# A decoder layer on eight cores: GpSimd's first low half placed behind the normalised rows, and 22 dummy products moved ahead of the transposes

**Profiler page.** One profiled execution on the slowest core, in us unless ns is written; L12 is line 12 of the kernel. 1 busy time (PEld: TensorE's weight loads), 2 busy tenths in 40 slices (PEclk: granted clock), 3 DMA queues, 4 the chain that ended last, 5 costly groups with the idle time before them and its releaser, 6 DMA issues.

```text
span 253.8 us, 6126 instructions; the slowest of 8 cores (250.9 to 253.8 us)
## 1 busy us (share of the span) xinstructions
PE 235.2 (93%) x2595; PEld 195.7 (77%) x2595; DVE 146.1 (58%) x291; ACT 113.5 (45%) x180; POOL 151.5 (60%) x82
## 2 busy tenths in 40 slices
PE   1679999999999999999999999999999999989994
PEld 1669998878888767678899887788776767868783
DVE  2673755766668764245654554756765327999422
ACT  2364352347564644423267717776666562010000
POOL 5179844175499940304339999889988995050500
PEclk9979999999999999999999999999999999999999
DMA  7999615951222020007990259222207020000022
GB/s 130 315 323 323 231 46 177 308 163 48 86 83 85 3 85 1 3 0 179 312 322 20 51 199 331 85 85 83 86 3 252 0 85 0 3 0 0 0 85 83
DMA packets 9119, 29.66 MB, mean 117 GB/s; under 512 B 1146, under 2 KB 1540, under 8 KB 9092
## 3 DMA queue, kind: packets, MB, share of 16 engines
q1 hardware_dynamic: 8496, 28.22, 34.8%
q10 hardware_dynamic: 596, 1.05, 1.2%
HBM read 28.22 MB, written 1.05 MB: 115 GB/s over the span
## 4 chain that ended last, share of the span: by engine, by line
PE 75%; DVE 11%; ACT 5%; issue 3%; DMA 3%; POOL 1%; SPq 0%; DVEq 0%; ACTq 0%
PE acc L845 12%; PE acc L1021 10%; PE acc L847 10%; PE acc L846 10%; PE heads L1006 6%; PE heads L961 6%; PE heads L847 3%; PE heads L845 3%; PE heads L846 3%; DMA xres<-in_x 3%; DVE mx L772 2%; ACT probs_a L542 2%; PE heads L874 2%; ACT probs_b L542 2%; PE heads L935 1%
## 5 line engine op out<-in xcount | busy, mean ns | idle before, releaser
L363 POOL TENSOR_TENSOR w_lo<-w_raw,w_hi 128x1024 fp32r<-128x1024 f32 x43 | 102.8, 2410 | 65.7 <-ACT w_hi L502 65.7
L502 ACT ACTIVATE w_hi<-w_raw 128x1024 fp32r<-128x1024 f32 x43 | 44.3, 1058 | 2.8 <-POOL w_raw L453 1.8
L772 DVE TENSOR_REDUCE mx<-heads 128x4 fp32r<-128x1024 f32 (+1 forms) x32 | 33.5, 1088 | 17.6 <-PE heads L961 9.5
L845 PE MATMUL acc<-ht_hi,w_hi 128*128 128x256 f32 x144 | 43.3, 301 | 0.0
L846 PE MATMUL acc<-ht_hi,w_lo 128*128 128x256 f32 x144 | 40.6, 282 | 0.0
L847 PE MATMUL acc<-ht_lo,w_hi 128*128 128x256 f32 x144 | 40.6, 282 | 0.0
L845 PEld LDWEIGHTS acc<-ht_hi,w_hi 128*128 128x128 f32 x144 | 27.3, 190 | 4.4 <-issue 3.2
L846 PEld LDWEIGHTS acc<-ht_hi,w_lo 128*128 128x128 f32 x144 | 27.4, 190 | 0.2
L847 PEld LDWEIGHTS acc<-ht_lo,w_hi 128*128 128x128 f32 x144 | 27.4, 190 | 0.0
L542 ACT ACTIVATE probs_a<-heads 128x1024 f32<-128x1024 f32 (+1 forms) x16 | 13.8, 916 | 18.8 <-PE heads L1012 13.1
L542 ACT ACTIVATE probs_b<-heads 128x1024 f32<-128x1024 f32 (+1 forms) x16 | 13.8, 916 | 11.1 <-PE heads L1012 7.6
(11 more groups left out here) (213 smaller groups left out, 491.2 us busy)
## 6 DMA issues: line engine op xcount, KB each, us to landing
w_raw<-in_chunks SPq DMA_DIRECT2D x43, 512.0 KB, 6.2
xres<-in_x SPq DMA_DIRECT2D x4, 256.0 KB, 5.6
c_raw_lo<-in_ctx SPq DMA_DIRECT2D x2, 512.0 KB, 8.5
out_x<-xres ACTq DMA_DIRECT2D x4, 256.0 KB, 2.6
bo_sb<-in_bo SPq DMA_DIRECT2D x1, 512.0 KB, 7.2
c_raw_hi<-in_chunks SPq DMA_DIRECT2D x1, 512.0 KB, 6.9
c_raw_lo<-in_chunks SPq DMA_DIRECT2D x1, 512.0 KB, 7.7
h_raw_hi<-in_chunks SPq DMA_DIRECT2D x1, 512.0 KB, 5.7
```

What stands on the lines that cost most here:

```text
L363: tensor_tensor(lo, raw_place(c), hi.bitcast(FP32), ALU.subtract).then_inc(lo_split[PLACE[c]], 1)
L502: return nc.scalar.activation(dst, src, ACT.Copy)
L772: nc.vector.reduce_max(mx[n % 2][:, qt, :].rearrange("p (g d) -> p g d", d=HD)[:, :, 0], by_block_of_heads[:, :, qt, 0:nk], AX.X).then_inc ...
L845: high = nc.tensor.matmul(dst, left[0], right[0], start=first, stop=False)
```

**Old kernel.**

- time, three runs: 254.27 us median, 254.15 to 255.12
- the profiled execution: 255.72 us; its slowest core (core 1) has a span of 253.8 us
- spans of the 8 cores: 250.9 to 253.8 us
- busy on core 1: PE 235.2 us (93%), DVE 146.1, ACT 113.5, GpSimd 151.5

**Computes.**

```python
def _layernorm(x, axis=-1, eps=1e-05):
    m = jnp.mean(x, axis=axis, keepdims=True)
    v = jnp.var(x, axis=axis, keepdims=True)
    return (x - m) / jnp.sqrt(v + eps)

def reference(x, ctx_4096, ...):          # x: (8, 256, 1024) f32, ctx_4096: (8, 256, 1024) f32
    ...
    # causal self-attention: 32 query heads, 8 key/value heads of 32, rotary positions
    x = x + _L0_attn_ref(_layernorm(x, axis=-1), L0_attn_Wq, L0_attn_Wk, L0_attn_Wv, L0_attn_Wo)
    # cross-attention on ctx_4096, the same heads, with biases, no mask
    x = x + _L0_xattn_ref(_layernorm(x, axis=-1), ctx_4096, ctx_4096, ...)
    # linear layer: activations quantised to fp8 by blocks of 128, weights with block scales
    x = x + _L0_ffn_ref(_layernorm(x, axis=-1), L0_ffn_weight, L0_ffn_weight_scale)
    return x
```

**Modification.** GpSimd waits for both normalised tiles of x before its first low half. Of the dummy products, 84 now stand ahead of the transposes and 16 behind them; the sum goes from 98 to 100.

```diff
-WARM_UP = {"before x": 62, "x": 36, "before y": 0, "y": 16}
+WARM_UP = {"before x": 84, "x": 16, "before y": 0, "y": 16}
...
+            pool.wait_ge(xn_ready, TT)
             for c in range(CHUNK["O0.3"]):
                 split(c)
             split_context()
```

**Predicted.** The start of TensorE's real products, hanging on the normalised rows, was taken to set the time. The slowest span falls from 253.8 to about 250.5; discounting core 1's dip, 2.2 us off 254.3 gives 252.1 us, range 251.0 to 253.5.

**Effect.** Faster: a run takes 0.57% less time than it did.

The changed kernel took 252.99 us (median of 20 executions, 252.68 to 254.84); the kernel before took 254.62 us (median of 20, 253.76 to 255.73). The ratio is put at 0.9943, with a 95% interval of 0.9926 to 0.996 (the two medians alone give 0.9936): a small gain, but clear of the noise. By the medians it is 1.6 us, 0.6 us short of the 2.2 us that were forecast.

What follows compares the result with a forecast made beforehand.

Steps and rivals of the forecast that it cites:

- The row tile: Second normalised row tile on VectorE: 0.81 us instead of 2.84 with GpSimd held back, 2.0 us less ahead of the second transposes.
- From K0.0 on: First K0.0 product to the end: 234.0 to 234.2 us whenever it starts, so that start sets each core's end.
- the stretch from the transposes to K0.0: Opening on core 5: both transposes 2.1 us, then last copy and low half 1.3, giving a start near 16.4.
- The forecast's tail of 1.3 us: Between the transposes and K0.0 on core 5: the last copy and low half, put at 1.3 us.
- the forecast's middle case: Start of K0.0 on core 5: near 16.4 us instead of 18.2, 1.8 us earlier.
- The forecast start of K0.0 on core 5: First real products on core 5: near 16.4 us, after 84 dummies ending at 13.1, transposes, last copy and low half.
- The 22 dummies ahead: Ahead of core 5's transposes: not free, at 0.06 us each they end at 13.1, 0.7 after the first rows.
- The clock: Core 1, clock halved between 15 and 18 us: gains 3.5 if shorter idle keeps it up; not counted on in every execution.

**Why the prediction was right about the cause, and where its sum was too large.**

The main cause of the measured gain is the wait. With the wait alone, the dummies left at 62 and 36, the kernel took 252.94 us, against 252.99 us for the full change and 254.62 us for the kernel before. With the dummies moved and no wait it took 253.93 us. Among the executions in which no core's clock fell the medians are 252.94 us with the wait alone, 252.95 with the full change, 253.78 with the dummies alone and 254.17 for the kernel before. So the moved dummies alone are worth 0.4 us, and to the wait they add nothing measurable.

**The row tile: right.** The forecast was that VectorE's second row tile, 2.84 us beside GpSimd's first low half, would take 0.81 us. It did, on every core: the two tiles took 1.53 us in place of 3.58. The mechanism is an order. Whichever of the two instructions begins second waits for the first one's end. This is seen both ways in this case. On seven cores of the kernel before GpSimd was first, and VectorE's tile took 2.84. On core 2 of the same execution the low half came later, and GpSimd was the one to wait:

```profile
L653 DVE TENSOR_SCALAR xn<-xres,mv,rstd x2: 806/809/812, 10.9 to 11.6; 128x1024 f32<-128x1024 f32 x2
...
L363 POOL TENSOR_TENSOR w_lo<-w_raw,w_hi x4: 2355/2394/2757, 11.9 to 19.3; 128x1024 fp32r<-128x1024 f32 x4
```

With GpSimd waiting for the first row tile only, VectorE was always first, and the kernel took 253.16 us, about the time of the full change. The Trainium skill, page "SBUF — State Buffer", section "SBUF: two separate sides", says that VectorE (in a 2-port mode, or with two inputs in SBUF) and GpSimd share a port pair as an "exclusive lock, not a bandwidth split", held for a whole instruction by whoever starts first. The trace agrees: 2.84 us for VectorE's tile in second place, 2.76 for GpSimd's low half in second place, and 0.81 us for VectorE's tile in first place.

**From K0.0 on: right but for one core.** That everything from the first product of K0.0, the first real work of TensorE, to the end takes the same time whenever it starts (234.0 to 234.2 us) held on seven of eight cores after the change. On core 3 it was 234.96, because a weight load at 185 us landed after 6.39 us and GpSimd waited 2.81 us for it. The prediction had no term for that. It is why the slowest span of that execution was 251.4 and not 251.1. In the executions profiled with the wait and other dummies or for one tile, single cores took 234.45, 234.61 and 235.06 us, and without the wait none was above 234.3; whether the earlier start makes such cores more frequent is left open.

**The step that failed: the stretch from the transposes to K0.0.** The forecast put the transposes at 2.1 us and the last copy and low half behind them at 1.3 us, 3.4 in all. The eight cores measured 4.12 to 4.60. Once the transposes come in one piece, VectorE's four low halves (0.62 us each) run in one row of 2.48 us behind ScalarE's first copy, so the transposes no longer decide when the drains end. The forecast's tail of 1.3 us is about two low halves, as in the kernel before: there, on core 5, VectorE made two of the four from 14.89 to 16.16 beside the second transposes (15.02 to 16.11), and only the last two, 1.29 us, stood behind them. The rows of core 0 after add up: transposes from 12.50 to 14.42, first copy from 13.15, low halves from 13.78 to 16.26, three of the four begun at 14.4 us or later, K0.0 at 16.68. On three cores another 0.3 to 0.5 us went to ScalarE, which makes the next weight chunk's high half before it drains: with that copy put behind the drains, K0.0 came 4.12 to 4.20 us after the transposes on all cores. The core that had 1.53 us for its row tiles already before showed the limit in advance: there 4.94 us lay between the transposes and K0.0.

**What that makes of the sum.** From the first row tile to K0.0 the cores' median went from 6.81 to 5.52 us, 1.3 us and not the 1.8 of the forecast's middle case. Among executions in which no core's clock fell the medians are 254.17 and 252.95 us, 1.2 us apart, which is about that same 1.3. The forecast start of K0.0 on core 5, near 16.4 us, was met at 16.54, but by luck: the transposes there began at 11.94 us and not at 13.1, and the 1.2 us that this gave were lost again behind them.

**The 22 dummies ahead: right that they are not free, wrong on which core pays.** The forecast had them hold core 5's transposes by 0.7 us, since the 62 had taken 6.36 us there. After the change the 84 took 6.20 us on core 5 and ended before the rows were ready. Over the cores they took 6.20 to 7.37 us, and on five of the eight they held the transposes by 0.35 to 1.01 us, on core 0 until 12.50 with the first row tile done at about 11.3. In the time this was not seen: with the wait and the dummies left at 62 and 36 the kernel took 252.94 us, and with 62 and 16 the four undisturbed executions were at 252.75, too few to tell from 252.95.

**The clock: the direction was right, the weight was not seen.** The forecast did not count on the halved clock that one core of the profiled execution showed. It was the rule: in 18 of 29 executions of the kernel before at least one core had a mean clock of 0.993 or less, and those took 255.37 us in the median against 254.17 for the others. After the change it is 3 of 20. So the measured 1.6 us are 1.2 us of an earlier K0.0 and, for the rest, the executions that no longer lose about as much again to one core's clock. That remainder of 0.4 us stood in no term of the sum; without it the gain would have been 1.2 us against the 2.2 forecast, so that the time came as near as it did partly by luck. What keeps the clock up is not the place of the dummies. With the wait and 62 dummies ahead of the transposes and 36 behind, none of 6 executions had a fallen clock; with 62 and 16, eight of 12 had. The runs show that it fell often only where TensorE stood idle twice, ahead of the transposes and again between or soon behind them. That is not enough to bring it down: with the wait and 62 and 36 dummies one core stood idle for 0.91 and 1.24 us and kept a mean clock of 0.998. Why it falls on one core and not on another is not settled.

**What to carry to other kernels.**

Where VectorE's single-source pass over an SBUF tile is on the path and GpSimd works beside it, compare that pass's shortest and longest time: 0.81 and 2.84 us for equal work is a queue and not a slow instruction, and making GpSimd come second is worth the difference up to the next limit. Find that limit before you add up the gain, by walking the drains as a series and not by moving the old tail forward: here 2.0 us saved at the source were 1.3 us at the first real product. And when times lie in two groups, look at the cores' mean clocks of every execution, since a change of an idle stretch can move executions from one group to the other.

**What the runs showed of the hardware that was not expected.**

- The exclusion between VectorE and GpSimd costs whoever begins second: 2.0 us for VectorE behind a low half of 2.4 us, but only 0.4 us for GpSimd behind a row tile of 0.81 us. VectorE's low halves of the transposes, with one operand in PSUM, showed nothing of it: 0.68 us each, one begun every 0.6 us, beside a GpSimd that never paused, and 0.69 us for the same operation at 227 us, where GpSimd was idle.
- The same 84 dummies took 6.20 to 7.37 us on eight cores of one execution, since their pace rises at a different moment on each: core 5 went from 12 in a microsecond to 22 between 8 and 10 us, core 6 between 10 and 12 us. The granted clock of the profile reads 1.00 through all of it. The Trainium skill, page "TensorE: Matmul & The Clock Gate", section "What's actually happening", calls the number of matmuls at the low clock at a kernel's start run-variable; the change of pace agrees, the granted clock does not show it.
- Idle stretches of 0.36 to 1.60 us ahead of the transposes (62 and 36 dummies), or of 1.05 to 1.50 us behind the dummies (84 and 16), seldom brought the clock down (in none of 6 and 3 of 20 executions); with both (62 and 16) it fell in 8 of 12. The stretches are those of one profiled execution each, and single cores differ.
- One weight load can take 6.4 us where its neighbours' took 3.2 to 4.9, late in the kernel, and it reached the end of its core as 0.8 us through GpSimd. In another run (the wait with 62 and 16 dummies) it took 6.0 us on one core and GpSimd waited 2.5 us for it.
